# Second layer in plain float32 with mixed matrices straight from DMA, the mask applied while mixing, and two x loads issued earlier

**Profiler page.** One profiled execution on the slowest core, in us unless ns is written; L12 is line 12 of the kernel. 1 busy time (PEld: TensorE's weight loads), 2 busy tenths in 40 slices (PEclk: granted clock), 3 DMA queues, 4 the chain that ended last, 5 costly groups with the idle time before them and its releaser, 6 DMA issues.

```text
span 1336.3 us, 29565 instructions
## 1 busy us (share of the span) xinstructions
PE 1252.7 (94%) x8128; PEld 1135.6 (85%) x8129; DVE 705.2 (53%) x1158; ACT 507.9 (38%) x937; POOL 617.0 (46%) x379
## 2 busy tenths in 40 slices
PE   8989969999999999999999999788888895999998
PEld 7989958888888888888888889788888895887877
DVE  5676535445454454545454544667776774343333
ACT  4456413232223222322322223434444442565554
POOL 1244668026080260807183601865655566888400
PEclk9999979999999999999999999889999998899999
DMA  7267943113031130312131200222222227444211
GB/s 190 76 189 217 298 121 91 31 30 92 16 93 28 31 90 16 92 30 80 42 94 47 90 16 17 79 87 80 87 83 67 67 81 260 144 127 141 78 49 41
DMA packets 132439, 119.92 MB, mean 90 GB/s; under 512 B 64672, under 2 KB 115360, under 8 KB 132384
## 3 DMA queue, kind: packets, MB, share of 16 engines
q1 hardware_dynamic: 115248, 56.82, 15.8%
q0 software_dynamic: 17136, 62.40, 15.1%
HBM read 93.49 MB, written 25.69 MB: 89 GB/s over the span
## 4 chain that ended last, share of the span: by engine, by line
PE 84%; DVE 6%; issue 3%; ACT 2%; DMA 2%; POOL 1%; SPq 1%; DVEq 0%; ACTq 0%; POOLq 0%
PE bank L588 13%; PE bank L589 13%; PE bank L590 13%; PE bank L947 8%; PE bank L640 5%; PE bank L642 5%; PE bank L641 5%; PE bank L625 5%; PE bank L968 4%; PE bank L956 1%; DVE routing L1632 1%; PE bank L684 1%; PE bank L686 1%; PE bank L685 1%; PE bank L809 1%
## 5 line engine op out<-in xcount | busy, mean ns | idle before, releaser
L405 POOL TENSOR_TENSOR Wh<-raw,one 128x1024 fp32r<-128x1024 f32 x79 | 150.3, 1902 | 312.2 <-PE bank L642 287.0
L1480 DVE TENSOR_TENSOR FS<-bank,FS 128x512 f32<-128x512 f32 x200 | 138.0, 690 | 281.5 <-PE bank L590 240.0
L1024 ACT ACTIVATE FS<-bank 128x512 f32<-128x512 f32 x200 | 119.5, 598 | 330.1 <-PE bank L590 329.4
L588 PE MATMUL bank<-Wh,RS 128*128 (+1 forms) x576 | 227.3, 395 | 3.1 <-DVE Wl L1570 2.3
L589 PE MATMUL bank<-Wl,RS 128*128 (+1 forms) x576 | 226.6, 393 | 0.0
L590 PE MATMUL bank<-Wh,RS 128*128 (+1 forms) x576 | 225.2, 391 | 0.0
L407 POOL TENSOR_TENSOR Wl<-raw,Wh 128x1024 fp32r<-128x1024 f32 x79 | 190.8, 2415 | 6.2
L640 PE MATMUL bank<-Wh,RS 128*128 (+1 forms) x576 | 174.3, 303 | 0.0
L642 PE MATMUL bank<-Wh,RS 128*128 (+1 forms) x576 | 162.4, 282 | 0.0
L641 PE MATMUL bank<-Wl,RS 128*128 (+1 forms) x576 | 162.2, 282 | 0.0
L1031 ACT ACTIVATE RS<-bank 128x512 fp32r<-128x512 f32 x144 | 86.1, 598 | 172.4 <-PE bank L625 172.4
(11 more groups left out here) (202 smaller groups left out, 2688.2 us busy)
## 6 DMA issues: line engine op xcount, KB each, us to landing
raw<-in_w POOLq DMA_DIRECT2D x87, 512.0 KB, 4.2
mixes<-acc SPq DMA_DIRECT2D x16, 1024.0 KB, 9.8
raw<-mixes POOLq DMA_DIRECT2D x32, 512.0 KB, 4.2
FS<-in_xT SPq DMA_DIRECT2D x200, 64.0 KB, 2.4
acc<-in_b SPq DMA_DIRECT2D x8, 640.0 KB, 6.5
acc<-x SPq DMA_DIRECT2D x72, 64.0 KB, 2.2
out_rows<-FS SPq DMA_DIRECT2D x72, 64.0 KB, 2.0
acc<-in_x SPq DMA_DIRECT2D x32, 128.0 KB, 3.3
```

Of the source, the lines that this page charges most:

```text
L405: pool.tensor_tensor(hi, raw[:, k, :], ones_like(PIECE), ALU.mult).then_inc(done, 1)
L588: pe.matmul(ps, ah, bh, start=(i == 0), stop=False)
L1024: act.activation(gl[h], gate_ps[h][:, :], ACT.Gelu_apprx_tanh).then_inc(gelu_done, 1)
L1480: TT(hid[h], up_ps[h][:, :], gl[h], ALU.mult).then_inc(hid_done, 1)
```

**Starting point.**

- median of 3 runs: 1333.11 us (1328.85 to 1336.46)
- the profiled execution: 1337.89 us, span 1336.3 us
- PE, weight loads: 94%, 85% of the span
- DVE, ACT, POOL: 53%, 38%, 46%
- mean granted TensorE clock: 0.973
- PE busy in the 40 slices: 8989969999999999999999999788888895999998

**Reference program.**

```python
def layer0(x, logits, ...):   # top 2 of 8, plus the shared expert, gelu(x G) * (x U) @ D
    ...
def layer1(x, y, weight, mask, bias):
    masked_w = weight * mask[None, :, :]                # (8, 256, 256) * (256, 256)
    w_bot = jnp.einsum('bg,got->bot', y, masked_w)      # one 256 x 256 matrix per batch
    return jnp.einsum('bnt,bot->bno', x, w_bot) + bias
def layer2(x, w, W_base, b_base, As, Bs):
    h = jnp.einsum('btc,erc->bter', x, As)
    return x @ W_base.T + b_base + 2.0 * jnp.einsum('bter,eor,be->bto', h, Bs, w)
def layer3(x, onehot, ...):   # expert = argmax; silu(x Wup + b) * (x Wgate + b) @ Wdown + b
    ...
x = x + layer0(x, cond); x = x + layer1(x, cond, ...); x = x + layer2(x, cond, ...); x = x + layer3(x, cond, ...)
```

**Modification.** The mask is laid out like the weights and multiplied into each raw weight piece by GpSimd before the piece is stacked for mixing, with the third raw buffer for the mask (the weights keep two). So the spilled mixtures are masked already. In the late stage one DMA of 1 MB brings each mixed matrix into one of two buffers as float32; layer 1 reads it there, with x1 unsplit, in one float32 product for three fp32r ones. GpSimd's masking and splitting, ScalarE's `mixed_hi` and VectorE's `x1_lo` are gone from the late stage. The two mask loads of SyncE are gone, and its x loads for the first two chosen groups stand ahead of the last home loads and spills.

```diff
-        x1p = [t[:, SPARE:SPARE + 768].rearrange("p (k n) -> p k n", n=192) for t in (Wh, Wl)]
+        x1p = X1[:, :].rearrange("p (k n) -> p k n", n=192)
+        mats = [Wh[:, MAT + 2 * PIECE * k:MAT + 2 * PIECE * (k + 1)].bitcast(F32) for k in range(2)]
...
+            def load_skill(g, p):
+                sp.wait_ge(xl_done, g - 1)
+                load_x(g, p, slot=g - S0)
+
+            sp.wait_ge(tables_ready, 1)
+            for g in range(S0, S0 + 2):
+                load_skill(g, g % 2)
             for pair in range(EARLY - 2, NU):
                 home_x(pair)
             for n in range(WPIECES - 4, WPIECES):
                 spill(n)
-            sp.wait_ge(tables_ready, 1)
-            sp.dma_start(mask1[:, :], mask[1]).then_inc(mask_in, 16)
...
-            with sp.Fori(S0 // 2, S1 // 2) as pair:
+            with sp.Fori(S0 // 2 + 1, S1 // 2) as pair:
...
-            sp.wait_ge(acc_done, S1)
-            sp.dma_start(maskt[0], mask[0]).then_inc(mask_in, 16)
...
-            for m in range(NRAW):
+            for m in range(2):
                 load(m, w1[m])
+                if m == 0:
+                    load(2, mask[0])
...
             for n in range(WPIECES):
-                k = n // 2 % NRAW
+                m, k = n // 2, n // 2 % 2
                 if n % 2 == 0:
-                    pool.wait_ge(raw_in[k], 16 * (n // 6) + 16)
+                    pool.wait_ge(raw_in[k], 16 * (m // 2) + 16)
+                    pool.wait_ge(raw_in[2], 16 * m + 16)
+                    pool.tensor_tensor(raw[:, k, :], raw[:, k, :], raw[:, 2, :], ALU.mult).then_inc(masked, 1)
+                    pool.wait_ge(masked, m + 1)
+                    if m + 1 < WPIECES // 2:
+                        load(2, mask[m + 1])
                 pool.wait_ge(stack_hi, n + 1)
...
-            def mix_in(n, buffer, after=None):
-                for i, c in enumerate((1, 0)):
-                    pool.wait_ge(raw_in[c], at_raw[c] + 16 * n + 16)
...
-                    pool.tensor_tensor(here, here, by_batch, ALU.mult).then_inc(masked, 1)
...
-                    pool.tensor_tensor(Wl[:, at:at + PIECE], raw[:, c, :], Wh[:, at:at + PIECE].bitcast(F32),
-                                       ALU.subtract).then_inc(mix_split, 1)
...
+            def load_mix(u, buffer):
+                pool.dma_start(mats[buffer], mixes[bass.ds(u, 1)].rearrange("a p n -> p (a n)"))\
+                    .then_inc(mix_in[buffer], 16)
...
             pool.wait_ge(down_done, 2 * S1)
+            load_mix(0, 0)
+            load_mix(1, 1)
...
             with pool.Fori(1, UL - 1) as k:
                 pool.wait_ge(l1_done, 4 * k - 2)
-                mix_in(2 * k, 0, after=k + 1)
+                load_mix(UE - 1 + k, 0)
                 pool.wait_ge(l1_done, 4 * k)
-                mix_in(2 * k + 1, 1, after=UE + k)
+                load_mix(1 + k, 1)
...
             def layer1(n, buffer):
-                pe.wait_ge(x1l_done, n + 1)
-                pe.wait_ge(mix_split, 2 * n + 2)
+                pe.wait_ge(x1t_done, n + 1)
+                pe.wait_ge(mix_in[buffer], 8 * (n - buffer) + 16)
...
-                            pe.matmul(ps, xh_, mh, start=first and pair == 0, stop=False, skip_group_check=True)
-                            pe.matmul(ps, xh_, ml, start=False, stop=False, skip_group_check=True)
-                            mm = pe.matmul(ps, xl_, mh, start=False, stop=last, skip_group_check=True)
+                            mm = pe.matmul(ps, x1p[:, 2 * pair + c, S * j:S * j + P],
+                                           m.rearrange("p (q b r) -> p b q r", q=8, b=4)[:, 2 * pair + j],
+                                           start=first and pair == 0, stop=last, skip_group_check=True)
...
             def stack(n):
-                k, here = n // 2 % NRAW, half_rows(n)
-                if n % 2 == 0:
-                    act.wait_ge(raw_in[k], 16 * (n // 6) + 16)
+                k, here = n // 2 % 2, half_rows(n)
+                act.wait_ge(masked, n // 2 + 1)
...
-            def mixed_hi(n, buffer):
...
-            def x1_lo(n):
```

More of the change, by code:

```diff
@@ L94, in build @@
         routing = sb("routing", [P, 1720])
-        X2 = sb("X2", [P, 4 * D], F32R)
+        X1 = sb("X1", [P, 3 * D])
         yB = sb("yB", [P, 4 * NB], F32R)[:, :]
@@ L99, in build @@
         weight0 = sb("weight0", [P, NR0])
-        mask1 = sb("mask1", [P, D])
         Y1 = sb("Y1", [P, NSH, E])
@@ L129, in build @@
         diag_int = acc[:, NB - 1, NB + 4:NB + 8].bitcast(I32)
-        x1p = [t[:, SPARE:SPARE + 768].rearrange("p (k n) -> p k n", n=192) for t in (Wh, Wl)]
+        x1p = X1[:, :].rearrange("p (k n) -> p k n", n=192)
+        mats = [Wh[:, MAT + 2 * PIECE * k:MAT + 2 * PIECE * (k + 1)].bitcast(F32) for k in range(2)]
         rsplit = [t[:, SPARE + 768:SPARE + 1024] for t in (Wh, Wl)]
-        x2h, x2l = X2[:, 0:2 * D], X2[:, 2 * D:4 * D]
-        maskt = [acc[:, NB, :], mask1[:, :]]
+        x2h, x2l = (Wl[:, MAT + 2 * D * k:MAT + 2 * D * (k + 1)] for k in range(2))
         kept, x3out = (raw[:, 2, 2 * D * k:2 * D * (k + 1)] for k in range(2))
@@ L185, in build @@
         stack_hi, stack_lo = sem("stack_hi"), sem("stack_lo")
-        masked, mix_hi = sem("masked"), sem("mix_hi")
+        masked, mix_in = sem("masked"), [sem(f"mix_in{k}") for k in range(2)]
         mixed_in = [sem(f"mixed_in{k}") for k in range(2)]
@@ L197, in build @@
         split_step = sem("split_step")
-        pads_made, l2_split, mix_split, split3 = sem("pads_made"), sem("l2_split"), sem("mix_split"), sem("split3")
+        pads_made, l2_split, split3 = sem("pads_made"), sem("l2_split"), sem("split3")
         primed, up_pre, gate_pre, out_pre = sem("primed"), sem("up_pre"), sem("gate_pre"), sem("out_pre")
         biases_in, biases_added = sem("biases_in"), sem("biases_added")
-        mask_in = sem("mask_in")
         diag_step, diag_ready = sem("diag_step"), sem("diag_ready")
@@ L209, in build @@
         cross_done, join_step, x1_done, t1_done = sem("cross_done"), sem("join_step"), sem("x1_done"), sem("t1_done")
-        x1h_done, x1l_done, l1_done = sem("x1h_done"), sem("x1l_done"), sem("l1_done")
+        x1t_done, l1_done = sem("x1t_done"), sem("l1_done")
         z_done, kept_done, t2_done = sem("z_done"), sem("kept_done"), sem("t2_done")
@@ L299, in _ @@
                     .then_inc(biases_in, 16)
-            with sp.Fori(S0 // 2, S1 // 2) as pair:
+            with sp.Fori(S0 // 2 + 1, S1 // 2) as pair:
                 for k in range(2):
-                    g = 2 * pair + k
-                    sp.wait_ge(xl_done, g - 1)
-                    load_x(g, k, slot=g - S0)
+                    load_skill(2 * pair + k, k)
             def load_late(t):
@@ L438, in _ @@
                 pool.wait_ge(stack_lo, n + 1)
-                if n % 2 == 1 and n // 2 + NRAW < WPIECES // 2:
-                    load(k, w1[n // 2 + NRAW])
+                if n % 2 == 1 and m + 2 < WPIECES // 2:
+                    load(k, w1[m + 2])
             def expert_at(chosen, turn, top):
@@ L447, in w0_piece @@
                 return w0[bass.ds(e, 1), :, i * PIECE:(i + 1) * PIECE].rearrange("a p n -> p (a n)")
-            before = [48, 48, 32]
+            before = [64, 64, 128]
             def expert(turn, slot, this, after=None, end=None, stacks=False):
@@ L489, in _ @@
             at_raw = [before[k] + 32 * (E + 1) for k in range(NRAW)]
[L491 to L494, removed]
-            def mix_in(n, buffer, after=None):
-                for i, c in enumerate((1, 0)):
-                    pool.wait_ge(raw_in[c], at_raw[c] + 16 * n + 16)
-                    here = raw[:, c, :].rearrange("p (q b r) -> p q b r", q=8, b=4)
-                    by_batch = maskt[c].rearrange("p (q r) -> p q r", q=8).unsqueeze(2).broadcast_to([P, 8, 4, 32])
-                    pool.tensor_tensor(here, here, by_batch, ALU.mult).then_inc(masked, 1)
-                for i, c in enumerate((1, 0)):
-                    at = MAT + 2 * PIECE * buffer + PIECE * c
-                    pool.wait_ge(mix_hi, 2 * n + i + 1)
-                    pool.tensor_tensor(Wl[:, at:at + PIECE], raw[:, c, :], Wh[:, at:at + PIECE].bitcast(F32),
-                                       ALU.subtract).then_inc(mix_split, 1)
[L507 to L510, removed]
@@ L512, in _ @@
-            load_mix(0)
+            def load_mix(u, buffer):
+                pool.dma_start(mats[buffer], mixes[bass.ds(u, 1)].rearrange("a p n -> p (a n)"))\
+                    .then_inc(mix_in[buffer], 16)
             load(2, w2)
             pool.wait_ge(down_done, 2 * S1)
[L515 to L518, removed]
+            load_mix(0, 0)
@@ L519, in _ @@
+            load_mix(1, 1)
+            pool.memset(x1p[:, :, S:2 * S], 0.0).then_inc(pads_made, 1)
             pool.wait_ge(raw_in[2], at_raw[2] + 16)
             split(2, L2AT, l2_split, 0)
-            mix_in(1, 1, after=UE)
             with pool.Fori(1, UL - 1) as k:
```

(46 more changed lines are left out.)

**Outcome.** Run time went down by 2.9%.

The changed kernel takes 1293.38 us (median of 4 runs, 1291.67 to 1294.03) against 1331.36 us before (median of 4, 1328.85 to 1336.46): a ratio of 0.9708, 95% interval 0.9675 to 0.9741, or 38 us less. The profiled execution after has a span of 1290.1 us and a mean granted clock of 0.989; the one before lay near the top of its range, so stage times from the two traces add up to more (46.2 us) than the medians do.

A forecast was written before the change was run, and what follows sets the result against it. TensorE was taken to set the pace almost everywhere, losing time to other engines in the late stage and at the handover. From 1333 us, 20 for the late stage and a net 8 came off: 1305 us, range 1290 to 1322.

The forecast's parts named there:

- The main cause: Late stage: VectorE's SBUF-only join and keep, 2.9 and 2.5 us, hold TensorE; removing GpSimd's masking and splitting frees it.
- the late stage's gain: Late stage: 24 us of idle time plus 4 for the clock less 8 for float32, 20 us gained.
- The idle time: Late stage: TensorE idle 31.8 of 280 us because of VectorE; about 24 us of it goes.
- short handshakes: Late stage: 8 us of TensorE's idle time left standing after the change.
- The clock: Late stage: granted clock of 0.95 becomes steadier, 4 us gained.
- The price of float32: Late stage, layer 1: 16 float32 records of 0.21 us, 3.4 us against 2.89; 8 us lost over 16 units.
- Eight mask multiplications fall into GpSimd's pauses, 1 us: First stage: eight GpSimd multiplications of 2.4 us fit into its pauses, charged with 1 us.
- The way to the other side: Float32 records stay at 0.41 us on warm TensorE, 60 us in all, kernel near 1357 us; chance of slower 0.05.
- The handover: Before the chosen groups: loading x first returns 12.3 us of TensorE idle, less 3 for GpSimd's clearing; net 8 with multiplications.

**Why the kernel got faster, and where the prediction was right and wrong.**

The prediction was 1305 us (1290 to 1322), faster with a chance of 0.91. The kernel took 1293.38 us: 38 us gained where 28 were forecast. The direction and the range held, but in part because misses offset each other. In the traces the late stage gave 44.9 us where 20 were forecast, everything ahead of it gave 5.0 where 8 were forecast, and the last layer took 3.7 us more where nothing was forecast; that is 46.2 us in all, 8 more than the medians show.

**The main cause was named, but as a slowdown and not as the wait that it is.** The prediction said that VectorE held TensorE in the late stage with additions of 2.5 to 2.9 us, and that taking GpSimd's work away would free it. That is the main cause. TensorE's waits for VectorE in that stage fell from 34.1 to 3.9 us, and with GpSimd's four operations per unit put back into the changed kernel, on scratch data and with nothing waiting for them, it took 1363.19 us and not 1293.38, and its late stage 344.7 us and not 270.3. (They lay closer together there than in the kernel before, so this is proof of the cause and not its size.) In the kernel before, all 68 VectorE operations with two operands in SBUF that took over 0.9 us ended a fixed time after a GpSimd operation did, 0.55 to 0.56 us for 128x512 and 0.28 to 0.29 us for 128x256: they stood still until then. Two GpSimd operations per unit laid over the first addition of a unit (it joins the unit's two partial sums, 128x512) made it take 2.4 us for 0.7 and cost 16 us (1309.27 us); laid over VectorE operations that read one operand from PSUM they cost nothing (1291.22 us). The Trainium skill, page "SBUF — State Buffer", section "Who interferes with whom", states this rule: a VectorE instruction with two SBUF inputs and a GpSimd instruction that reads SBUF contend for a shared read interface, and the one that comes second waits for the whole instruction of the other. These traces agree with it in both orders: where VectorE's operation started 0.23 us ahead (1039.85 against 1040.08) it kept its 0.68 us, and GpSimd's took 2.68 us in place of 2.40. With starts this close either can be the one held: in one unit the first addition started 0.27 us ahead (978.63 against 978.90) and still ended 0.56 us after GpSimd's operation. GpSimd's clearing of 7.2 us, which only writes, held no VectorE operation up: one with two operands in SBUF took 0.68 us in the middle of it.

**The size of the late stage's gain was underestimated: 20 us forecast, 44.9 measured in the traces.**

- The idle time: 24 us were to go, all of it VectorE's, with 8 us left for short handshakes. 35.7 us went (47.5 to 11.8 us, of which about 7 us is a load wait at the stage's end in both): 30.2 us of waits for VectorE, and 6.0 us of one wait of the first unit's layer 1 for GpSimd's split of its matrix. That second path was not in the prediction; it began before the window that was read, at 834.4 us. The 8 us were a guess without a row behind them: the waits for VectorE that stayed are 3.9 us.
- The clock: 4 us were credited. TensorE's busy time fell by 9.2 us while its second layer took 8 us more, so some 17 us came from the granted clock going from 0.94 to 0.99. With 24 fp32r matmuls per unit put back into the changed kernel the stage's matmuls, as many as before, took 249.8 us where they had taken 267.5. The window that the prediction had read, 280 us at 0.95, would have given an estimate of 14 us for five hundredths. What brings the clock down is only partly shown. It was low with waits for VectorE of up to 2.5 us (0.94 before) and of up to 6.1 us (0.93 with GpSimd's four operations back), and 0.99 in the changed kernel. But it was 0.99 as well with two GpSimd operations laid over the first addition, where TensorE waited for VectorE 23 times, all but once for 1.2 us or less: waits as such did not lower it.

**The price of float32 was right.** One float32 product in place of three fp32r ones was charged with 8 us, from the warm-up's records at half speed. With 24 fp32r matmuls per unit again and all else as in the changed kernel, the late stage took 262.1 us in place of 270.3: 8.2 us. The way to the other side, float32 records that do not get faster on a warm TensorE (6.6 us a unit), did not come: 16 records took 3.26 us. The layer's own matmuls thus got slower. What paid is that its operands no longer need GpSimd; what ScalarE's and VectorE's share of that work cost by itself was not tried.

**"Eight mask multiplications fall into GpSimd's pauses, 1 us" was wrong.** The mixing ended 9.0 us later than before. With the multiplications alone left out, loads kept, it ended 9.9 us earlier again, and the kernel took about 7 us less. GpSimd did have pauses of about 3 us there, but each was a wait for ScalarE's copy of the same piece. A multiplication ahead of that copy lengthens the chain from piece to piece, and ScalarE, which takes its list in order, stands in front of it with a GELU behind that TensorE needs; ScalarE waited for the multiplications for 8.4 us in all. The multiplications also met VectorE's operations with two operands in SBUF, the wait of the late stage once more: 19 of them took 19.4 us with the multiplications and 13.0 us without. Which of the two ways cost more is open. Of the 9.9 us only 3.7 us reached the start of the late stage. GpSimd's splits of the first chosen expert and its clearing then held VectorE for 8.3 us and TensorE for part of that, and the clock after the mixing was lower (0.96 against 1.00).

**The handover was about right, the sum up to the late stage was not.** The forecast was 12.3 us of TensorE's idle time back, less 3 us for GpSimd's clearing: 9.3 us, and 8 us with the 1 us for the multiplications. The stage of the handover and the chosen groups got 14.0 us shorter between the traces. With the multiplications left out, so that the mixing ended about as early as in the kernel before, it was 7.8 us shorter than before; the other 6.2 us go with the later end of the mixing, which leaves GpSimd's clearing less exposed. Putting the two x loads back cost 8.1 us in that stage and 6.4 us in the median. Up to the late stage the gain was thus 14.0 less 9.0, 5.0 us: the mask in the first stage and the earlier x loads about cancel, and nearly the whole gain is the late stage's.

**What to carry to other kernels.**

When a VectorE operation takes several times what its shape costs elsewhere, look whether both of its operands lie in SBUF and lay its end beside the end of the GpSimd operation that was running: if they are a fixed short time apart (0.55 us here for 128x512), it waited. Moving GpSimd's work under VectorE operations that read PSUM can then be worth as much as removing it: here two operations a unit (66 us) cost nothing so placed; whether all four would fit was not tried. A pause of an engine is free for new work only if the pause does not end with something that the new work delays: ask what the pause waits for before filling it.

**What was not expected of the hardware.**

- GpSimd's operations of 2.4 us moved together behind layer 1 made the kernel slower (1363.19 us) than the kernel before (1331.37 us) that had as many of them and did more on VectorE and ScalarE. Where they lie mattered more than how many there are: 66 us of them cost nothing in one place, 68 us cost 16 us in another.
- The operation that came first was not slowed. GpSimd's operations of 128x1024 kept a median of 2.40 us while VectorE's first addition of each unit waited for them; with four in a row, where VectorE's operations came between them, their median was 2.46 us and the longest took 2.81 us.
- A float32 product of 256 columns takes two records, 0.20 us each on a warm TensorE (3.26 us by 16); the fp32r matmuls of 256 columns around it are 0.12 us apart.
